# Context product of a graph attention layer in plain f32 with a ones column, in place of a product of f16 and bf16 parts

**Trace summary.** The page is one execution under the profiler, slowest core; times in us unless marked ns, Lnnn a source line. Parts: engine busy times, 40 slices in busy tenths (PEclk is TensorE's granted clock), DMA queues, the critical chain, the costliest instruction groups (busy, mean ns, idle before and its releaser), DMA issues.

```text
span 2289.9 us, 42541 instructions
## 1 busy us (share of the span) xinstructions
PE 1773.9 (77%) x13328; PEld 1493.5 (65%) x13328; DVE 1669.9 (73%) x4347; ACT 1283.8 (56%) x3089; POOL 487.0 (21%) x539
## 2 busy tenths in 40 slices
PE   3577886887878788786887878688777868878775
PEld 2456765776666667666676666677666667766654
DVE  4368686876868778686777868687686867768674
ACT  1247465564746557475565746556474646646563
POOL 0212131302204032221402213131221302213010
PEclk8889998998889989898998988899898998888997
DMA  3031222204123130322204132220412322032030
GB/s 115 1 110 34 87 67 71 65 20 116 38 71 79 40 101 20 107 47 71 66 21 123 30 91 64 71 66 20 116 38 80 75 70 66 20 99 56 19 84 10
DMA packets 73405, 145.59 MB, mean 64 GB/s; under 512 B 10528, under 2 KB 29728, under 8 KB 73120
## 3 DMA queue, kind: packets, MB, share of 16 engines
q1 hardware_dynamic: 73120, 142.13, 23.5%
HBM read 66.59 MB, written 8.39 MB: 33 GB/s over the span
## 4 chain that ended last, share of the span: by engine, by line
issue 35%; PE 31%; DVE 16%; ACT 9%; POOL 4%; DMA 2%; SPq 1%; DVEq 1%; POOLq 0%; ACTq 0%
PE front L513 6%; PE turned L653 3%; DVE probsT_lo L940 3%; ACT probsT_hi L1082 2%; PE front L502 2%; PE front L503 2%; PE front L504 2%; PE mixed L668 2%; PE turned L513 2%; DVE norm_r_stats L747 2%; ACT masked L1075 2%; PE back L646 1%; PE front L552 1%; DVE HTr L811 1%; DVE masked L934 1%
## 5 line engine op out<-in xcount | busy, mean ns | idle before, releaser
L940 DVE SCALAR_TENSOR_TENSOR probsT_lo<-turned,probsT_hi 128x512 f16<-128x512 f32 x512 | 352.7, 689 | 97.2 <-ACT probsT_hi L1082 89.7
L653 PE MATMUL turned<-ident,masked 128*128 128x128 f32 x2048 | 348.9, 297 | 54.8 <-ACT masked L1075 54.8
L1075 ACT ACTIVATE masked<-masked,minus_top 128x512 f32<-128x512 f32 x512 | 370.2, 723 | 16.6
L934 DVE CUSTOM_DVE_ANT_0 masked<-back,adj_b 128x512 f32<-128x512 f32 x512 | 348.6, 681 | 30.4 <-PE back L646 30.0
L646 PE MATMUL back<-k_stack,q_stack 128*128 128x512 f32 x512 | 251.5, 496 | 111.5 <-DVE top L934 93.7
L1082 ACT ACTIVATE probsT_hi<-turned 128x512 f16<-128x512 f32 x512 | 296.1, 578 | 46.1 <-PE turned L653 45.6
L653 PEld LDWEIGHTS turned<-ident,masked 128*128 128x128 f32 x2048 | 233.5, 150 | 81.1 <-ACT masked L1075 70.0
L668 PE MATMUL mixed<-v_parts,probsT_hi 128*128 128x96 bf16 x2048 | 256.0, 217 | 27.7 <-DVE probsT_lo L940 17.0
L668 PEld LDWEIGHTS mixed<-v_parts,probsT_hi 128*128 128x128 f16 x2048 | 179.6, 102 | 140.3 <-issue 66.6
L1073 ACT ACTIVATE minus_top<-top 128x1 f32<-128x1 f32 x512 | 102.5, 200 | 282.7 <-DVE top L934 280.1
L668 PE MATMUL mixed<-v_parts,probsT_lo 128*128 128x96 bf16 x2048 | 251.1, 214 | 0.0
(11 more groups left out here) (179 smaller groups left out, 4739.5 us busy)
## 6 DMA issues: line engine op xcount, KB each, us to landing
adjT_f<-in_adjT SPq DMA_DIRECT2D x16, 1024.0 KB, 7.6
adj_f<-in_adj SPq DMA_DIRECT2D x16, 1024.0 KB, 9.5
adj_b<-in_adj SPq DMA_DIRECT2D x16, 1024.0 KB, 11.5
q_stack<-bT_hi SPq DMA_DIRECT2D x128, 128.0 KB, 2.5
q_stack<-bT_lo SPq DMA_DIRECT2D x128, 128.0 KB, 2.4
k_stack<-g_hi SPq DMA_DIRECT2D x128, 128.0 KB, 2.4
k_stack<-g_lo SPq DMA_DIRECT2D x128, 128.0 KB, 2.4
x<-in_x SPq DMA_DIRECT2D x16, 512.0 KB, 4.0
```

Source lines behind the costliest of these rows:

```text
L653: last = nc.tensor.transpose(turned.tile(t)[:, cols(k)], masked[:, t % SLOTS, cols(k)], ident[:])
L934: back.drain(nv.tensor_tensor_reduce(out=masked[:, t % SLOTS], in0=back.tile(u)[:], in1=adj_b[:, t % 4], scale=1.0, scalar=-3e38, op0=ALU. ...
L940: turned.drain(nv.scalar_tensor_tensor(probsT_lo[:, t % 2], turned.tile(t)[:], PROB_SCALE, probsT_hi[:, t % 2], ALU.mult, ALU.subtract), t)
L1075: act(masked[:, t % SLOTS], masked[:, t % SLOTS], ACT.Exp, bias=minus_top[:, t:t + 1], accum_out=prob_sum[:, t:t + 1]).then_inc(exp_done.s ...
```

**Starting point.**

| what | before |
|---|---|
| median of 3 executions | 2296.13 us (2282.11 to 2302.7) |
| span of the profiled execution (first to last instruction; its own device time is not among the three listed) | 2289.9 us |
| PE busy | 1773.9 us (77%) |
| PEld (weight load) busy | 1493.5 us (65%) |
| DVE busy | 1669.9 us (73%) |
| ACT busy | 1283.8 us (56%) |
| POOL busy | 487.0 us (21%) |
| mean granted TensorE clock | 0.896 |

**Reference program.**

```python
h = jnp.maximum(_layernorm(x, axis=-1), 0.0)          # [16, 512, 256]
q, k, v = (proj(Wq, bq), proj(Wk, bk), proj(Wv, bv))  # 8 heads of 32
scores = jnp.einsum('bhqd,bhkd->bhqk', q, k) * SCALE
scores = scores * (adj_matrix + bond_matrix)[:, None, :, :]
attn = jax.nn.softmax(scores, axis=-1)
ctx = jnp.einsum('bhqk,bhkd->bhqd', attn, v)
ctx = ctx.transpose(0, 2, 1, 3).reshape(b, seq_len, EMBED_DIM)
x = x + jnp.einsum('bse,fe->bsf', ctx, Wo) + bo
```

**Modification.** The values stay in f32 with a column of ones behind each head's 32 columns, so the context product (33 columns wide) gives the row sums as well. The transposed probabilities are copied once, as f32 and unscaled, by ScalarE, and that copy frees the PSUM bank; VectorE's step of the lower half and the steps that split the values are gone, and so is the row sum of the exponential. Weighing is done once for 8 tiles: a reciprocal of the 8 sums and one multiplication out of PSUM. The positions of the front steps move up by one slot where the head of the loop lost a slot.

```diff
 PACE = {
     "tensor": [("scores", 1), ("context", -3), ("probs", -1)],
-    "vector": [("scores", 0), ("probs", -2), ("weigh", -3)],
+    "vector": [("scores", 0), ("weigh", -3)],
...
-        if 0 <= u < NT and stage == "weigh" and u % 4 == 3:
-            step.append(("back", stage, u // 4))
+        if 0 <= u < NT and stage == "weigh" and u % PAIR == PAIR - 1:
+            step.append(("back", stage, u // PAIR))
...
-    PARTS = 3
+    VW = HD + 1
...
-        mixed = banks("mixed", 8)
+        mixed = banks("mixed", NT // PAIR)
...
-        v_parts = sb("v_parts", [P, NTILE, HEADS, PARTS, HD], BF16)
+        v = sb("v", [P, NTILE, HEADS, VW])
...
-        prob_sum = sb("prob_sum", [P, NT])
         prob_inv = sb("prob_inv", [P, NT])
-        probsT_hi, probsT_lo = sb("probsT_hi", [P, 2, N], F16), sb("probsT_lo", [P, 2, N], F16)
+        probsT = sb("probsT", [P, 2, N])
...
             def context(b, t):
                 if t == 0:
-                    wait(pe, v_part1, b, 1)
-                    wait(pe, v_part2, b, 1)
-                    wait(pe, v_part3, b, 1)
-                if t % 4 == 0:
-                    mixed.wait_free(pe, b, t // 4)
+                    for g in range(2):
+                        back.wait_drained(pe, b, B_VALUES + g)
+                if t % PAIR == 0:
+                    mixed.wait_free(pe, b, t // PAIR)
                 turned.wait_drained(pe, b, t)
-                dst = mixed.tile(t // 4)[:, (t % 4) * PARTS * HD:(t % 4 + 1) * PARTS * HD]
+                dst = mixed.tile(t // PAIR)[:, (t % PAIR) * VW:(t % PAIR + 1) * VW]
                 for k in range(NTILE):
-                    v = v_parts[:, k, head_of(t)].rearrange("p c d -> p (c d)")
-                    for part in (probsT_hi, probsT_lo):
-                        last = nc.tensor.matmul(dst, part[:, t % 2, cols(k)], v,
-                                                start=(k == 0 and part is probsT_hi),
-                                                stop=(k == NTILE - 1 and part is probsT_lo))
+                    last = nc.tensor.matmul(dst, probsT[:, t % 2, cols(k)], v[:, k, head_of(t)],
+                                            start=(k == 0), stop=(k == NTILE - 1))
                 last.then_inc(context_done.semaphore, 1)
 
             def turn_ctx(b, t):
-                wait(pe, ctx_done, b, HEADS)
+                wait(pe, ctx_done, b, NT // PAIR)
...
             def values(b, g):
                 u = B_VALUES + g
+                if g == 0:
+                    wait_for_earlier_batches(ve, context_done, b)
                 back.wait_filled(ve, b, u)
-                back.drain(nv.tensor_tensor(ctx_n[:, pair(g)], halves(back.tile(u)), rows4(bv_rows, 2), ALU.add), u)
-
-            def value_parts(b, n):
-                if n == 1:
-                    wait(ve, v_rest1, b, 1)
-                    nv.tensor_copy(v_parts[:, :, :, 1], ctx_n[:].rearrange("p t (h d) -> p t h d", d=HD)).then_inc(
-                        v_part2.semaphore, 1)
-                    return
-                for g in range(2):
-                    back.wait_drained(ve, b, B_VALUES + g)
-                wait_for_earlier_batches(ve, context_done, b)
-                nv.tensor_copy(v_parts[:, :, :, 0], ctx_n[:].rearrange("p t (h d) -> p t h d", d=HD)).then_inc(
-                    v_part1.semaphore, 1)
+                back.drain(nv.tensor_tensor(v[:, pair(g), :, 0:HD], heads_of(halves(back.tile(u))),
+                                            heads_of(rows4(bv_rows, 2)), ALU.add), u)
 
             def scores(b, t):
 
@@ -935,25 +919,20 @@
                                                    in1=adj_b[:, t % 4], scale=1.0, scalar=-3e38, op0=ALU.mult,
                                                    op1=ALU.max, accum_out=top[:, t:t + 1]), u)
 
-            def probs(b, t):
-                wait(ve, probsT_upper, b, t + 1)
-                turned.drain(nv.scalar_tensor_tensor(probsT_lo[:, t % 2], turned.tile(t)[:], PROB_SCALE,
-                                                     probsT_hi[:, t % 2], ALU.mult, ALU.subtract), t)
-
-            def weigh(b, h):
-
-                wait(ve, context_done, b, 4 * (h + 1))
-                head = head_of(4 * h)
-                dst = ctx_n[:, :, head * HD:(head + 1) * HD]
-                src = mixed.tile(h)[:, 0:NTILE * PARTS * HD].rearrange("p (q c d) -> p q d c", q=NTILE, c=PARTS)
-                mixed.drain(nv.tensor_reduce(dst, src, AX_X, ALU.add), h)
-                wait(ve, exp_done, b, 4 * (h + 1))
-                nv.reciprocal(prob_inv[:, 4 * h:4 * h + 4], prob_sum[:, 4 * h:4 * h + 4]).then_inc(
+            def weigh(b, j):
+
+                wait(ve, context_done, b, PAIR * (j + 1))
+                tile = mixed.tile(j)[:, 0:PAIR * VW].rearrange("p (t c) -> p t c", c=VW)
+                inv = prob_inv[:, PAIR * j:PAIR * (j + 1)]
+                nv.reciprocal(inv.rearrange("p (t o) -> p t o", o=1), tile[:, :, HD:VW]).then_inc(
                     prob_inv_done.semaphore, 1)
-                mixed.wait_drained(ve, b, h)
-                wait(ve, prob_inv_done, b, h + 1)
-                inv = prob_inv[:, 4 * h:4 * h + 4].rearrange("p (q o) -> p q o", o=1).broadcast_to([P, NTILE, HD])
-                nv.tensor_tensor(dst, dst, inv, ALU.mult).then_inc(ctx_done.semaphore, 1)
+                wait(ve, prob_inv_done, b, j + 1)
+                dst = heads_of(ctx_n[:])[:, :, j::PER_TILE].rearrange("p q m d -> p m q d")
+                weight = inv.rearrange("p (m q o) -> p m q o", m=PAIR // NTILE, o=1)
+                mixed.drain(nv.tensor_tensor(dst, tile[:, :, 0:HD].rearrange("p (m q) d -> p m q d", q=NTILE),
+                                             weight.broadcast_to([P, PAIR // NTILE, NTILE, HD]), ALU.mult), j)
+                mixed.wait_drained(ve, b, j)
+                ve.sem_inc(ctx_done.semaphore, 1)
...
-                act(masked[:, t % SLOTS], masked[:, t % SLOTS], ACT.Exp, bias=minus_top[:, t:t + 1],
-                    accum_out=prob_sum[:, t:t + 1]).then_inc(exp_done.semaphore, 1)
+                act(masked[:, t % SLOTS], masked[:, t % SLOTS], ACT.Exp, bias=minus_top[:, t:t + 1]).then_inc(
+                    exp_done.semaphore, 1)
 
             def probs(b, t):
                 if not (isinstance(b, int) and b == 0 and t < 2):
                     wait(ac, context_done, b, max(t - 1, 0))
                 turned.wait_filled(ac, b, t)
-                act(probsT_hi[:, t % 2], turned.tile(t)[:], ACT.Copy, scale=PROB_SCALE).then_inc(
-                    probsT_upper.semaphore, 1)
+                turned.drain(act(probsT[:, t % 2], turned.tile(t)[:], ACT.Copy), t)
...
+            ng.memset(v[:, :, :, HD:VW], 1.0).then_inc(consts, 1)
...
-            def value_parts(b, n):
-                def heads(tensor):
-                    return tensor[:].rearrange("p t (h d) -> p (t h) d", d=HD)
-
-                parts = v_parts[:].rearrange("p t h c d -> p (t h) c d")
-                if n == 0:
-                    wait(gp, v_part1, b, 1)
-                    ng.tensor_tensor(heads(ctx_n), heads(ctx_n), parts[:, :, 0], ALU.subtract).then_inc(
-                        v_rest1.semaphore, 1)
-                    return
-                wait(gp, v_part2, b, 1)
-                ng.tensor_tensor(parts[:, :, 2], heads(ctx_n), parts[:, :, 1], ALU.subtract).then_inc(
-                    v_part3.semaphore, 1)
```

More of the change, by code:

```diff
@@ L7 @@
 F32R = mybir.dt.float32r
-F16 = mybir.dt.float16
-BF16 = mybir.dt.bfloat16
 ALU = mybir.AluOpType
@@ L15 @@
 DMA = 16
-CONSTS = 5
+CONSTS = 6
 LN_EPS = 1e-5
@@ L19 @@
 TINY = 1e-38
-PROB_SCALE = 1024.0
 class Signal:
@@ L107 @@
     ("late", "aggregate3", 0), ("late", "aggregate3", 1), ("back", "keys", 0), ("back", "keys", 1),
-    ("back", "keep", 0), ("back", "values", 0), ("back", "values", 1), ("back", "value_parts", 0),
-    ("back", "base2", 0),
+    ("back", "keep", 0), ("back", "values", 0), ("back", "values", 1), ("back", "base2", 0),
 ]
@@ L113 @@
 NT = 32
+PAIR = 8
 PACE = {
     "tensor": [("scores", 1), ("context", -3), ("probs", -1)],
-    "vector": [("scores", 0), ("probs", -2), ("weigh", -3)],
+    "vector": [("scores", 0), ("weigh", -3)],
     "scalar": [("scores", 0), ("probs", -1)],
@@ L128 @@
     "tensor": [
-        0, 2, 2, 2, 2, 2, 2, 5, 8, 9, 11, 14, 16, 16, 20, 20, 21, 22, 26, 26, 26, 27, 27, 27, 28, 28, 28,
-        28, 29, 30, 32, 33, 35, 38, 41, 42, 42, 43, 44, 45, 46, 47, 47, 48, 48, 49, 49, 51, 52, 56, 56],
+        0, 2, 2, 2, 2, 2, 2, 5, 8, 9, 11, 14, 16, 16, 19, 19, 20, 21, 25, 25, 25, 26, 26, 26, 27, 27, 27,
+        27, 28, 29, 31, 32, 34, 37, 40, 41, 41, 42, 43, 44, 45, 46, 46, 47, 47, 48, 48, 50, 51, 55, 55],
     "vector": [
-        0, 1, 3, 3, 3, 3, 5, 5, 10, 10, 13, 19, 19, 19, 21, 23, 24, 25, 27, 27, 27, 27, 27, 27, 28, 30, 30,
-        30, 31, 31, 33, 34, 36, 40, 41, 42, 43, 44, 45, 45, 47, 47, 47, 48, 50, 50, 50, 53, 54, 55, 56],
```

(25 more changed lines are left out.)

**Outcome.** Run time went up by 2.4%.

| what | before | after |
|---|---|---|
| median, us (range) | 2289.12 (2277.04 to 2302.7) | 2344.9 (2336.3 to 2351.7) |
| ratio to before, 95% interval | | 1.0241 [1.0201, 1.028] |
| span of the profiled execution, us | 2289.9 | 2334.5 |
| PE busy, us | 1773.9 (77%) | 1958.8 (84%) |
| PEld busy, us | 1493.5 (65%) | 1800.7 (77%) |

A forecast was written before the change was run, and what follows sets the result against it. The prediction took no single engine as the bound: the chain of waits passes through VectorE (73%) and TensorE (77%) in turn. It summed 2296 - 140 + 40 to about 2196 us, range 2090 to 2325.

The forecast's parts named there:

- the cost term: TensorE's context product in the attention loop: eight f32 weight loads at 0.055 us, 0.44 us a tile against 0.36, +41 us.
- how much of VectorE's work was path: VectorE in the attention loop: of some 420 us of work removed, a third counted as path, about 140 us saved.
- The prediction's own way to a slower end: TensorE's f32 loads at 0.115 us, +287 us, half on path; saving cut to 100 us; about 2340 us; slower, chance 0.15.
- The reading that VectorE mostly waited for ScalarE before the old step: Lower half of the probabilities on VectorE: its 97 us of idle time before it mostly waited for ScalarE's half.

**Why the prediction was wrong.**

The prediction was 2196 us with a range of 2090 to 2325; the time is 2344.9 us, against 2289.12 before. It took the change for a saving of about 140 us on VectorE against a cost of about 40 us on TensorE. As measured, the saving is about 63 us and the cost about 117 us; both are read off the changed kernel with its context product in another type, f32r, told below.

**Main cause: the f32 weight loads.** A context product of a tile is eight records of TensorE, each with a load of 128 x 128 stationary weights. Before, with f16 weights, the eight took 0.36 us in the chain of waits; with f32 weights they take 0.81 us, 0.45 x 512 = 230 us more work on TensorE. Two records and loads of the kernel before, 0.04 us after each other, and the eight of a tile of the changed kernel, of which the first begins at 1178.1 us and the last at 1178.8 us (durations in ns, shortest, median and longest; first and last start in us):

```profile
1156.08 0.21 PE L668 MATMUL mixed<-v_parts,probsT_lo 128*128 128x96 bf16 x1
1156.08 0.10 PEld L668 LDWEIGHTS mixed<-v_parts,probsT_hi 128*128 128x128 f16 x1
1156.12 0.21 PE L668 MATMUL mixed<-v_parts,probsT_hi 128*128 128x96 bf16 x1
1156.12 0.10 PEld L668 LDWEIGHTS mixed<-v_parts,probsT_lo 128*128 128x128 f16 x1
```

```profile
L662 PEld LDWEIGHTS mixed<-v,probsT x8: 188/192/192, 1177.9 to 1178.7; 128*128 128x128 f32 x8
L662 PE MATMUL mixed<-v,probsT x8: 192/277/277, 1178.1 to 1178.8; 128*128 128x33 f32 x8
```

The runs show that it is the loads. With 48 columns streamed in place of 33 the eight records still took 0.82 us. Where two of them follow each other closely, at the start of a tile, they are 0.029 us apart (0.042 with 48 columns), so a record alone does not need the 0.112 us. And with the operands held as f32r, the F32R of the code, with which TensorE runs the product as four records and loads in place of eight, they took 0.35 us and the kernel 2227.55 us, 117 us less, with all else of the change in place.

**The step that failed first: the cost term.** The prediction took one load to cost 0.055 us, since two loads of the transposes began 0.05 us apart, and so 0.44 us for the tile and 41 us for the kernel. The transposes' steady distance of 0.115 us it took for an upper bound. The loads run close to that bound: over all tiles of the changed kernel the median distance between neighbouring context records is 0.112 us, against 0.043 us with f16. The pair that it read was the first two loads of a tile's transposes. In the kernel before these begin 0.061 us apart (median over the tiles), and the next ones 0.111 and 0.109 us apart. So the first distance of a group is no pace; the distance inside a long row is.

The Trainium skill, page "TensorE: Matmul & The Clock Gate", section "LDWEIGHTS (loading the stationary operand)", gives the time of a load as its columns divided by 1.2, in nanoseconds, so an estimate of 107 ns for 128 columns. The trace agrees for f32 and f32r, with 112 and 111 ns between records, most of them at a granted clock of 1.00 (the 2.4 GHz level); at 0.5 (1.2 GHz) the f32 records were 213 ns apart, and the f16 records with 43 ns stay far below 107. The section "Weight-path perf modes" of the same page of the Trainium skill says that a fast load of weights is used when there are 128 of them and their type is not FP32; the 43 ns between the f16 records are in line with it, and f32r at 111 ns behaves as f32 does.

**The step that failed second: how much of VectorE's work was path.** The prediction counted a third of some 420 us as path, 140 us. The work did fall by 433 us, but with VectorE's lower half alone left out of the kernel before, which takes 301 us of work, the time fell by only 24 us. Before the change TensorE idled 13.2 us in the attention stretch of a graph (from its first scores to its last context product), and 14.0 us without the lower half: the wait moved. TensorE's wait for ScalarE's exponential rose from 54.8 to 94.5 us. Leaving out the row sum of ScalarE's exponential alone gave nothing (ratio 1.001), and leaving out both gave 2.0%. This fits two engines that stand in the same round of a tile, where each hides what the other one saves; how much more the two give together is open, since the intervals of the lower half alone (0.9848 to 0.9921) and of both (0.973 to 0.9873) touch. The changed kernel with the f32r product has TensorE's step at 0.35 us, as before the change (0.36), and is 2.8%, 63 us, faster than before. So about 63 us is what the rest of the change is worth, not 140.

**The sum as measured.** The saving of 63 us and the cost of 117 us are both taken through the f32r kernel, so that they give about the measured 56 us between them is no second check. Of the 0.46 x 512 = 236 us by which TensorE's eight loads take longer than four, 117 us showed. Between these two kernels TensorE's idle time over the whole span fell by 72 us (447.6 to 375.7), which covers a part of the rest; what became of the remainder is not shown. Seen from the other side, the changed kernel with a step of VectorE put back as large as the old one (689 ns a tile) takes 2400.39 us, 110 us over before.

**What was right.** The prediction's own way to a slower end had f32 loads at 0.115 us, half of the cost on the path (143 us) and a saving of 100 us, and gave 2340 us with a chance of 0.15. Its mechanism is the one that the runs show. That its time came within 5 us is in part luck: cost and saving were both smaller, 117 and 63 us, and the two errors nearly cancel. The reading that VectorE mostly waited for ScalarE before the old step (89.7 of 97.2 us of idle time) was right as well, and should have told that ScalarE is next in line: taking away an engine that waits for another one leaves the other one's time.

Open is what the values' splitting and the weighing in eights are worth by themselves; neither was tried alone.

**What to carry to other kernels.**

Where few columns are streamed through freshly loaded weights, count weight loads and take their pace from a long row of them in the trace; the data type of the operands can double a product's time without a change in the number of records (0.36 to 0.81 us for eight here). Before counting the work that leaves an engine as saved, look which wait of the bounding engine would end last without it: about the most that can be won is that engine's idle time in the stretch, and here, with VectorE's largest step left out, that idle time stayed (13.2 and 14.0 us a graph) because the wait passed to the next engine in the round.

**What was not expected of the hardware.**

- A plain f32 product with 33 columns and one with 48 columns cost the same, 0.81 and 0.82 us for eight records.
- The type f32r halves the records (2048 in place of 4096) but not the pace of one load: 0.111 us between records against 0.112.
- Records with f16 weights and 96 columns follow each other at 0.043 us, so a tile's product with the probabilities in two f16 halves was cheaper on TensorE (0.36 us) than the same product in f32 (0.81 us), although each of its eight records streams almost three times the columns.
